# Spectral mixing with four ky in one block-diagonal product, and the stores and loads of modes around it

### Which function is being tuned?

```python
def _L0_conv_ref(x, W):                      # W: (32, 32, 32, 32) = kx, ky, c, d
    xf = jnp.fft.rfft2(x, axes=(1, 2))
    low = xf[:, :32, :32, :]
    out_low = jnp.einsum('bxyc,xycd->bxyd', low, W.astype(xf.dtype))
    out_f = jnp.pad(out_low, ...)
    return jnp.fft.irfft2(out_f, s=(h, w), axes=(1, 2))

def step(carry, row):                        # second layer, over the 512 rows
    r = jax.nn.relu(conv_row(row + carry) + b)
    return (r, r)

def _gn(v, G=16, eps=1e-5): ...              # mean and variance of an image's groups of 2 channels

x = x + _L0_conv_ref(_gn(x), L0_conv_W)
x = x + _L1_conv_ref(_gn(x), L1_conv_w, L1_conv_b)
```

### Which lines change?

Each product now takes 128 rows: a quarter of 32 rows holds the channels for one block of eight ky, and `XCB` is block-diagonal, zero outside its blocks, so one product of 128 x 64 by 128 x 32 yields four ky. The weights are read in 4 KB runs with (kx, ky) on the partitions, and VectorE transposes their 32 x 32 blocks. The products of a group of four kx fill one PSUM bank; ScalarE copies it for a store ordered by kx, VectorE for a second one ordered by ky, from which `O` is loaded with 4 KB runs. ScalarE forms the squares of `O`. The last image's modes are turned on SyncE's queue instead of ScalarE's.

```diff
     O_dram = nc.dram_tensor("modes_out", (2 * B, M, M, C), F32, kind="Internal").ap()
+    O_sums_dram = nc.dram_tensor("modes_out_by_ky", (2 * B, M, C, M), F32, kind="Internal").ap()
     V_dram = nc.dram_tensor("row_spectra", (H // VCH, G * 64, BG, VCH * C), F32, kind="Internal").ap()
...
+        XCB = region(48, 64).rearrange("p (r n) -> p r n", r=8 * B)
         sums = sb("sums", 4 * C * B)
...
-        O_part = region(16, 32)
-        spec = region(48, 32)
+        spec = region(16, 32).rearrange("p (g n) -> p g n", g=8)
+        O_part = region(112, 16)
+        O_part_sums = region(144, 16)
         LV = region(80, 32).rearrange("p (i m d) -> p i m d", i=BG, m=64)
-        O = region(112, 16).rearrange("p (b n) -> p b n", b=BG)
+        O = region(48, 16).rearrange("p (b n) -> p b n", b=BG)
+        O_squares = region(32, 16).rearrange("p (b n) -> p b n", b=BG)
...
-        def load_modes(eng, h):
-            for ri in range(2):
-                for i in range(BG):
-                    rows = 64 * h + 32 * ri
-                    src = O_dram[2 * (BG * h + i) + ri].rearrange("kx ky d -> ky kx d")
-                    eng.dma_start(O[rows:rows + 32, i].rearrange("p (kx d) -> p kx d", d=C), src).then_inc(o_in[h], 16)
...
-            sp.wait_ge(squared, 2 * (B * TILES - 2))
-            sp.wait_ge(z_copied, 2 * (B * TILES - 2))
-            for kx in range(M):
+            sp.wait_ge(squared, 2 * B * TILES)
+            sp.wait_ge(z_copied, 2 * B * TILES)
+            for q in range(4):
+                for kx in range(4):
+                    rows = slice(32 * q + 8 * kx, 32 * q + 8 * kx + 8)
+                    src = spec_w.rearrange("(g x) (q k) c d -> x q k g (c d)", x=4, q=4)[kx, q]
+                    sp.dma_start(spec[rows], src).then_inc(spec_in, 16)
+            turn_modes(sp, B - 1, last_x_stored, 1, last_xc_in)
+            sp.wait_ge(xcb_zero, 2)
+            for b, count in ((0, B - 1), (B - 1, 1)):
+                sp.wait_ge(xc_scaled, b + count)
                 for q in range(4):
-                    sp.dma_start(spec[32 * q:32 * q + 32, kx * 256:(kx + 1) * 256].rearrange("c (k d) -> c k d", k=8),
-                                 spec_w[kx, 8 * q:8 * q + 8].rearrange("k c d -> c k d")).then_inc(spec_in[kx // 4], 16)
+                    rows = slice(32 * q, 32 * q + 32)
+                    sp.dma_start(XCB[rows, 2 * B * q + 2 * b:2 * B * q + 2 * (b + count), :],
+                                 XC[rows, 2 * b:2 * (b + count), :]).then_inc(xcb_in, 16)
             for part in range(2):
-                sp.wait_ge(o_copied, 8 * (part + 1))
-                for q in range(4):
-                    src = O_part[32 * q:32 * q + 16, 4096 * part:4096 * (part + 1)].rearrange("r (kx n) -> r kx n", kx=16)
-                    dst = O_dram[:, 16 * part:16 * part + 16, 8 * q:8 * q + 8].rearrange("r kx k d -> r kx (k d)")
-                    sp.dma_start(dst, src).then_inc(o_stored, 16)
-            sp.wait_ge(o_stored, 128)
+                sp.wait_ge(o_copied, 4 * (part + 1))
+                for half in range(2):
+                    for q in range(4):
+                        rows = slice(64 * half + 16 * q, 64 * half + 16 * q + 16)
+                        ky = 8 * q + 4 * half
+                        sp.dma_start(O_dram[:, 16 * part:16 * part + 16, ky:ky + 4].rearrange("r kx k d -> r kx (k d)"),
+                                     O_part[rows, 2048 * part:2048 * (part + 1)].rearrange("r (kx n) -> r kx n", kx=16)
+                                     ).then_inc(o_stored, 16)
+            sp.wait_ge(o_stored, 256)
...
-            load_modes(sp, 1)
...
-            pool.wait_ge(o_stored, 128)
-            load_modes(pool, 0)
+            for s in range(2):
+                pool.wait_ge(squared, 2 * (B * TILES - 2 + s))
+                pool.wait_ge(z_copied, 2 * (B * TILES - 2 + s))
+                nc.gpsimd.memset(region(48 + 32 * s, 32), 0.0).then_inc(xcb_zero, 1)
+            pool.wait_ge(o_sums_copied, 8)
+            for half in range(2):
+                for q in range(4):
+                    rows = slice(64 * half + 16 * q, 64 * half + 16 * q + 16)
+                    ky = 8 * q + 4 * half
+                    pool.dma_start(O_sums_dram[:, ky:ky + 4].rearrange("r k d m -> r (k d m)"), O_part_sums[rows, :]
+                                   ).then_inc(o_sums_stored, 16)
+            pool.wait_ge(o_sums_stored, 128)
+            for h in range(2):
+                for ri in range(2):
+                    rows = slice(64 * h + 32 * ri, 64 * h + 32 * ri + 32)
+                    src = O_sums_dram.rearrange("(h i ri) ky d m -> h ri ky i (d m)", h=2, ri=2)[h, ri]
+                    pool.dma_start(O[rows], src).then_inc(o_in, 16)
...
-            pe.wait_ge(xc_scaled, 1)
-            for e in range(16):
-                if e % 2 == 0:
-                    pe.wait_ge(spec_in[e // 2], 16 * 4 * 4)
-                wait(pe, o_copied, e - 3)
-                for n in range(16):
-                    kx, k = 2 * e + n // 8, n % 8
-                    at = C * (8 * kx + k)
-                    for q in range(4):
-                        rows = slice(32 * q, 32 * q + 32)
-                        last = nc.tensor.matmul(ps[e % 4][32 * q:32 * q + 16, C * n:C * (n + 1)],
-                                                XC[rows, :, M * k + kx], spec[rows, at:at + C],
-                                                start=True, stop=True)
+            pe.wait_ge(xcb_in, 128)
+            for g in range(8):
+                pe.wait_ge(spec_turned, g + 1)
+                for x in range(4):
+                    for k in range(4):
+                        n = 4 * x + k
+                        for half in range(2):
+                            ky = 4 * half + k
+                            at = C * (8 * x + ky)
+                            last = nc.tensor.matmul(ps[g][64 * half:64 * half + 64, C * n:C * (n + 1)],
+                                                    XCB[:, :, M * ky + 4 * g + x], spec[:, g, at:at + C],
+                                                    start=True, stop=True)
                 last.then_inc(mix_done, 1)
...
-            turn_modes(act, B - 1, last_x_stored, 1, last_xc_in)
             act.wait_ge(var_ready, 1)
             nc.scalar.activation(small[:, 3, :], small[:, 2, :], ACT.Sqrt).then_inc(root_done, 1)
-            for e in range(16):
-                act.wait_ge(mix_done, e + 1)
-                nc.scalar.activation(O_part[:, BANK * e:BANK * (e + 1)], ps[e % 4][:, :], ACT.Copy).then_inc(o_copied, 1)
+            for g in range(8):
+                act.wait_ge(mix_done, g + 1)
+                nc.scalar.activation(O_part[:, BANK * g:BANK * (g + 1)], ps[g][:, :], ACT.Copy).then_inc(o_copied, 1)
+            act.wait_ge(o_in, 64)
+            for i in range(BG):
+                nc.scalar.activation(O_squares[:, i], O[:, i], ACT.Square).then_inc(o_squared, 1)
...
+            def turn_weights(g):
+                v = spec[:, g].rearrange("p (j d) -> p d j", d=C)
+                nc.vector.transpose(v, v).then_inc(spec_turned, 1)
+            dve.wait_ge(spec_in, 256)
+            for g in range(2):
+                turn_weights(g)
             dve.wait_ge(root_done, 1)
             reciprocal_root(small[:, 2, :], small[:, 3, :], small[:, 4, :], small[:, 6, :])
+            def scale_modes(first, last):
+                zero_mode = XC[0:32, :, 0].rearrange("p (b ri) -> p b ri", ri=2)[:, first:last, 0]
+                link(nc.vector.scalar_tensor_tensor(zero_mode, small[0:32, 1, first:last], -0.5, zero_mode,
+                                                    ALU.mult, ALU.add))
+                for b in range(first, last):
+                    nc.vector.tensor_scalar(XC[:, 2 * b:2 * b + 2, :], XC[:, 2 * b:2 * b + 2, :],
+                                            small[:, 6, b:b + 1], None, ALU.mult).then_inc(xc_scaled, 1)
             dve.wait_ge(xc_in, 16 * 8 * (B - 1))
+            scale_modes(0, B - 1)
             dve.wait_ge(last_xc_in, 16 * 8)
-            zero_mode = XC[0:32, :, 0].rearrange("p (b ri) -> p b ri", ri=2)[:, :, 0]
-            link(nc.vector.scalar_tensor_tensor(zero_mode, small[0:32, 1, :], -0.5, zero_mode, ALU.mult, ALU.add))
-            for b in range(B):
-                ins = nc.vector.tensor_scalar(XC[:, 2 * b:2 * b + 2, :], XC[:, 2 * b:2 * b + 2, :],
-                                              small[:, 6, b:b + 1], None, ALU.mult)
-            ins.then_inc(xc_scaled, 1)
+            scale_modes(B - 1, B)
+            for g in range(2, 8):
+                turn_weights(g)
+            for g in range(8):
+                dve.wait_ge(o_copied, g + 1)
+                nc.vector.tensor_copy(O_part_sums.rearrange("p (k d x) -> p x k d", k=4, x=M)[:, 4 * g:4 * g + 4],
+                                      ps[g][:, :].rearrange("p (x k d) -> p x k d", x=4, k=4)).then_inc(o_sums_copied, 1)
             def sign_pairs(pp):
@@ -842,31 +894,24 @@
```

(43 more changed lines are left out.)

### What does the profiler show before the change?

One profiled execution on the slowest core, in us unless ns is written; L12 is line 12 of the kernel. 1 busy time (PEld: TensorE's weight loads), 2 busy tenths in 40 slices (PEclk: granted clock), 3 DMA queues, 4 the chain that ended last, 5 costly groups with the idle time before them and its releaser, 6 DMA issues.

```text
span 3433.1 us, 104625 instructions
## 1 busy us (share of the span) xinstructions
PE 3216.9 (94%) x43798; PEld 1662.8 (48%) x43798; DVE 2486.1 (72%) x4701; ACT 2009.8 (59%) x3988; POOL 55.1 (2%) x100
## 2 busy tenths in 40 slices
PE   6999999954699999999999999999999999999998
PEld 2333333333455555555555555555555555555554
DVE  4666566613488877877777878878888788888887
ACT  5666666613466665666665666656666566666665
POOL 1000000000000000000000000000000000000000
PEclk9999999966899999999999999999999999999999
DMA  9999999838788888887888888888888988888886
GB/s 403 420 409 404 408 408 404 347 60 209 217 227 229 233 229 253 240 229 220 219 258 232 231 228 232 241 248 229 236 230 234 269 234 233 234 234 227 238 239 179
DMA packets 1201373, 897.41 MB, mean 261 GB/s; under 512 B 73744, under 2 KB 1157136, under 8 KB 1168016
## 3 DMA queue, kind: packets, MB, share of 16 engines
q1 hardware_dynamic: 1195152, 885.40, 84.2%
q0 software_dynamic: 3504, 4.81, 0.5%
q10 hardware_dynamic: 2256, 0.52, 0.1%
HBM read 584.43 MB, written 306.18 MB: 259 GB/s over the span
## 4 chain that ended last, share of the span: by engine, by line
PE 85%; DMA 10%; issue 2%; DVE 1%; SPq 1%; ACT 0%; ACTq 0%; DVEq 0%
PE ps L593 38%; PE ps L552 15%; PE ps L619 9%; PE ps L420 9%; DMA arena<-in_x_dram 8%; PE ps L572 7%; PE ps L443 2%; PE ps L507 2%; DMA row_spectra<-arena 1%; PE ps L431 1%; PE ps L493 1%; SPq L293 1%; DMA arena<-modes_out 0%; DMA modes_out<-arena 0%; DVE arena L780 0%
## 5 line engine op out<-in xcount | busy, mean ns | idle before, releaser
L593 PE MATMUL ps<-arena,conv_w 64*64 64x512 f32 x12288 | 1440.3, 591 | 15.8 <-issue 15.7
L695 ACT ACTIVATE arena<-ps,bias 128x512 f32<-128x512 f32 x1024 | 703.4, 689 | 940.3 <-PE ps L593 883.9
L915 DVE SCALAR_TENSOR_TENSOR arena<-ps,neg_bias,arena 128x512 f32<-128x512 f32 x1022 | 767.3, 751 | 472.1 <-PE ps L593 417.5
L593 PEld LDWEIGHTS ps<-arena,conv_w 64*64 64x64 f32 x12288 | 501.0, 133 | 618.6 <-issue 558.7
L927 DVE TENSOR_TENSOR arena<-ps,arena 128x512 f32<-128x512 f32 x1024 | 655.1, 681 | 15.9 <-PE ps L619 15.8
L552 PE MATMUL ps<-arena,tables 64*64 64x256 f32 x8192 | 564.0, 390 | 18.2 <-DVE arena L905 14.1
L655 ACT ACTIVATE arena<-arena 128x512 f32<-128x512 f32 x640 | 408.4, 644 | 249.2 <-DMA arena<-in_x_dram 249.2
L619 PEld LDWEIGHTS ps<-tables,arena 64*128 64x128 f32 x8192 | 336.5, 138 | 425.0 <-issue 425.0
L420 PE MATMUL ps<-arena,tables 128*64 128x512 f32 x2048 | 484.4, 612 | 56.4 <-DMA arena<-in_x_dram 56.3
L712 ACT ACTIVATE arena<-ps,norm 128x256 f32<-128x256 f32 x1024 | 493.5, 569 | 1.0 <-PE ps L572 0.9
L619 PE MATMUL ps<-tables,arena 64*128 64x64 f32 x8192 | 450.0, 229 | 7.9 <-issue 6.0
(11 more groups left out here) (68 smaller groups left out, 848.8 us busy)
## 6 DMA issues: line engine op xcount, KB each, us to landing
arena<-in_x_dram SPq DMA_DIRECT2D x256, 1024.0 KB, 16.1
arena<-in_x_dram SPq DMA_DIRECT2D x512, 512.0 KB, 6.6
out_dram<-arena SPq DMA_DIRECT2D x256, 512.0 KB, 6.3
out_dram<-arena SPq DMA_DIRECT2D x512, 256.0 KB, 3.9
row_spectra<-arena SPq DMA_DIRECT2D x16, 2048.0 KB, 14.7
arena<-row_spectra SPq DMA_DIRECT2D x64, 512.0 KB, 3.9
arena<-modes_out SPq DMA_DIRECT2D x40, 128.0 KB, 11.7
arena<-in_L_conv_W_dram SPq DMA_DIRECT2D x128, 32.0 KB, 2.0
```

What stands on the lines that cost most here:

```text
L593: last = nc.tensor.matmul(ps[4 + g][to:to + 64, :], conv[rows, m, :], moving(g, m)[rows], start=(m == 0), stop=(m == 2))
L695: nc.scalar.activation(r[g][t % 2], ps[4 + g][:, :], ACT.Relu, bias=bias[:, 0:1]).then_inc(r_done, 1)
L915: nc.vector.scalar_tensor_tensor(u[g][:, :, :, 1:P + 1], ps[4 + g][:, :].rearrange("p (a q j) -> p a q j", a=2, q=2), neg_bias[:, 0:1], gx ...
```

### How fast was the old version?

| what | value |
| --- | --- |
| time, median of 3 executions | 3435.81 us (3432.73 to 3441.59) |
| time of the profiled execution | 3434.97 us |
| its span in the profile | 3433.1 us |
| PE, DVE, ACT, POOL busy, share of the span | 94%, 72%, 59%, 2% |
| granted TensorE clock, mean | 0.972 |
| 719 to 778 us: PE busy, granted clock | 30.33 of 59 us, 0.50 |
| 778 to 809 us: PE, DVE and ACT busy | 0 us |
| 832 to 872 us: DMA share, GB/s | 0.96, 318 |

### Did it help?

Change in run time: +1.1%.

The changed kernel takes 3473.41 us, median of 4 executions (3468.0 to 3479.92), against 3434.91 us before (3432.73 to 3441.59): ratio 1.0106, 95% interval 1.0083 to 1.0129. It is slower by 1.1%, some 36 us, where 3405 us had been forecast. The profiled execution took 3469.84 us, with a span of 3468.0 us.

What follows compares the result with a forecast made beforehand. It took the serial stretch of about 190 us between forward DFT and row loop, not limited by TensorE, as the bound. Its terms, 27 - 3 + 4 + 6 - 4 = 30 us saved, gave 3405 us, range 3390 to 3421.

Steps and rivals of the forecast that it cites:

- with VectorE's turns running ahead: In mixing: VectorE's transposes of the weights keep ahead of the products, within the estimate of 55 ns a record, 28 us.
- The products were forecast at 28 us: In mixing: 512 records, a quarter as many products, at an estimated 55 ns each take 28 us.
- The 79 ns: In mixing: half the width and a quarter of the columns should keep each record under 79 ns, or 40 us.
- The move of the scaled modes into the block-diagonal tile: Between scaling and products: an added step of about 4 us, of which 1 to 2 us come back.
- not 27: End of mixing: it comes about 27 us earlier, with the added move and the fewer products counted.
- Store and load of the products: From last product to landed LV, 32 us before: store 3 us more, loads 4 us less.
- the order of VectorE: Before LV is signed: two images' sums cost about 9 us, of which 4 us show.
- The 3 us that the prediction gave the store: Store after the last product: twice the issues and DMAs shared with the second copy add 3 us.
- The loads of LV: After the store: without the company of the 128-byte O loads they take 4 us less.
- The O loads off SyncE's queue: Ahead of the first store of row_spectra: it waits for its data alone, worth about 6 us.
- the forecast of 30 us less: Whole stretch ahead of the row loop: 27 - 3 + 4 + 6 - 4 = 30 us saved, none given back.
- The way to slower that the prediction named: In mixing: products over 110 ns at low clock, sums waiting for late O, 15 us lost, 3450 us; slower 0.03.

Runs made afterwards that it cites:

- the first four experiments: Edits to the changed kernel: weights into partitions four apart, 0.9996; weights from contiguous blocks, 3483.88 us; old weight loading, 1.0001; LV signed before sums, 1.0104 (ratios to kernel before).

### Why was the prediction wrong?

The main cause of the slower time is the loading of the weights. The changed kernel loads them in 16 DMAs, each into eight adjacent partitions of SBUF. They take 69 us, 682.7 to 751.7, at 61 GB/s, and VectorE's first transpose waits for all of them (43.9 us), with the scaling of the modes and all products behind it. With the same loads written into partitions four apart (called the weights spread below), and the products picking their columns to match, they ran at 205 GB/s, the products began 42.8 us earlier, and the kernel took 0.9996 of the time of before instead of 1.0106. (On the chip of that run the same adjacent loads, with only VectorE's order changed, took 1.0104.) The step of the prediction that failed: it let the products begin right behind the scaling and the move into the block-diagonal tile, "with VectorE's turns running ahead", the turns being the transposes of the weights. It so took the weights to be there, and gave their transfer no term and no row; the runs showed 43.9 us of waiting in its place. The DMAs' mean busy share is 0.5 with either layout; what differed was where they wrote. Reading each load from one contiguous block instead of at a pitch of 512 KB, in one execution, left it at 63.5 us.

The Trainium skill bears on this in two places. "SBUF — State Buffer", section "Door 1: The DMA port swizzle", has DMAs reach SBUF through 16 ports of about 27.2 GB/s, four neighbouring partitions on one; by it eight adjacent partitions, as here, reach two ports, an estimate of 54 GB/s, and eight partitions four apart reach eight, an estimate of 218 GB/s. The trace agrees with the second, 205 GB/s, and roughly with the first: the 61 GB/s measured are 12% more than the estimate allows, and why is not shown. "DMA: Bandwidth & Descriptors", section "Why a DMA increments its semaphore by 16 and not by 1", lets the outermost dimension, eight partitions here, set how many of the 16 engines take part, eight of them; the mean share of 0.5 in the traces agrees.

A second cost of the same kind: the store of the last image's modes was put on the same queue behind the weights, and landed after 47.5 us; with the weights spread it took 2.9 us. It landed with the weights, so it did not set the time by itself, but by these times it would not have been enough to start VectorE's transposes later; no run tried that.

The old loads are not faster in total. With 128 loads in 128-byte runs put back into the changed kernel, also started only after the last tile, and with the last image's modes and the copies into the block-diagonal tile on ScalarE's queue, the issue of the weights took 74 us, and the kernel still took 1.0001 of the time of before, as each group of products waits only for its own weights. So the loss is neither the later start nor the products of full height.

Point by point, for the rest:

- The products were forecast at 28 us, 55 ns a record; they took 36.7 us, 72 ns. The direction was right (58.2 us before), the size was off. The prediction scaled it from a record of 158 ns at 690 us, where the granted clock was 1.00 (689 to 692 us); the products ran at 0.51, the lower of TensorE's two levels (1.2 GHz), after the engine had stood idle since 706 us, and at 0.52 with the weights spread, after an idle time since 707 us. The 79 ns worked out from that record were therefore no bound at the lower level, though the products stayed under them. No run has these products at the higher level, so how much of the 72 ns the clock makes stays open.
- The move of the scaled modes into the block-diagonal tile was forecast at 4 us. It took 11.8 us in the changed kernel (end of scaling 760.1, first product 771.9), as also with the weights spread (717.3 to 729.1): eight DMAs whose issue alone takes 10.9 us.
- With both, the products end only 11 us earlier than before the change even without the wait for weights (765.8 us with the weights spread against 777.0), and not 27.
- Store and load of the products were forecast at 1 us less, and the order of VectorE at 4 us more. From the last product to the first inverse product it became 13.9 us more. The order cost 2.7 us: with both halves of LV signed ahead of the sums, the first inverse product came that much sooner after the last product. The store costs most of it: it had landed 21.0 us after the last product (808.6 to 829.6) instead of 12.1 us (777.0 to 789.1), because the second copy of the products shares the DMAs; with that second copy held back until the first had landed, the first landed after 8.4 us. The 3 us that the prediction gave the store were too few by about 6 us. The loads of LV, forecast 4 us quicker, took 21.7 us from the landed store to the landed LV (786.8 to 808.5) in the kernel with the weights spread and LV signed first, 19.9 before: no gain.
- The O loads off SyncE's queue were forecast to save 6 us ahead of the first store of row_spectra. From the first inverse product to that store there were 19.5 us before and 12.9 us with the weights spread: right, and 3 us more were saved between it and the row loop.

Without the waiting for weights these terms give -7 us at the start of the row loop (894.8 against 902.3 us in the traces), and the timed ratio of 0.9996 (0.9977 to 1.0014, that is -8 to +5 us) neither shows nor excludes it. Even with its missing term mended, the forecast of 30 us less would have been wrong.

The way to slower that the prediction named was products of over 110 ns and sums that wait for a late O. It was not what made the kernel slower: the products took 72 ns, and the time went ahead of them. Its second half did come, at a small price: VectorE's first sum waited for O until 847.0 us and the signing of LV stood behind two images' sums, the 2.7 us above.

### What carries over to other kernels?

A transfer that moves in front of an in-order engine gets a term of its own: bytes over a rate read from a row with the same destination partitions, not the same run length. A load into few partitions is better written four partitions apart than into adjacent ones (205 against 61 GB/s here), when the consumer's index allows it, as here by exchanging two factors of one index. Work that needs all of a large load stands behind the small steps that others wait for, or it waits piece by piece.

### What did the runs show that was not expected?

- The same DMA share of 0.5, sources and 4 KB runs gave 61 GB/s into eight adjacent partitions and 205 GB/s into eight partitions four apart.
- Copies within SBUF took 10.9 us of issue for eight DMAs that move 2 MB in total; in the chain of waits with the weights spread the first two are issued in some 0.6 us each and the next four in 1.6 to 2.3 us.
- The executions in which the first four experiments were timed spread more (the kernel before from 3435.4 to 3458.97 us), and the row loop alone, which no edit touched, took from 2530.1 to 2552.8 us in the eight traces: 2530.9 us before, 2530.1 with the change, 2537.5 with the weights spread, 2543.1 with the second store held back, and 2552.8 with the old loads put back. Between single executions, differences under some 20 us in the stage ahead of it can be read in a trace but hardly in the time. Why the row loop differs was not tested.
